# The read-out product as three rows of 22 numbers instead of 22 rows of three

## What was changed

The two matmuls of the read-out swap their sides: `in_sample` becomes the loaded weights and `neg_z` (or the broadcast sum) the moving side. The result in PSUM, the three tiles behind it and the output tensor are 3 by 22 and no longer 22 by 3, so the store has three rows of 88 bytes where it had 22 rows of 12 bytes. The host turns the output back.

```diff
-        e_y = sb("e_y", [ROWS, SPT])
-        d_y = sb("d_y", [ROWS, SPT])
-        y_out = sb("y_out", [ROWS, SPT])
+        e_y = sb("e_y", [SPT, ROWS])
+        d_y = sb("d_y", [SPT, ROWS])
+        y_out = sb("y_out", [SPT, ROWS])
...
-            act.activation(e_y[:], s_ps[0:ROWS, 0:SPT], ACT.Exp, scale=1.0 / P_SCALE, bias=neg_bf[0:ROWS, :]).then_inc(y_exp, 1)
+            act.activation(e_y[:], s_ps[0:SPT, 0:ROWS], ACT.Exp, scale=1.0 / P_SCALE, bias=neg_bf[0:SPT, :]).then_inc(y_exp, 1)
...
-            to = s_ps[0:ROWS, 0:SPT]
-            pe.matmul(to, neg_wfb_sum[:].to_broadcast([P, ROWS]), in_sample[:], start=True, stop=False)
+            to = s_ps[0:SPT, 0:ROWS]
+            pe.matmul(to, in_sample[:], neg_wfb_sum[:].to_broadcast([P, ROWS]), start=True, stop=False)
             pe.wait_ge(z_done, STREAMS)
-            pe.matmul(to, neg_z[:], in_sample[:], start=False, stop=True).then_inc(logits_ready, 1)
+            pe.matmul(to, in_sample[:], neg_z[:], start=False, stop=True).then_inc(logits_ready, 1)
...
-    out = nc.dram_tensor("out_y", (ROWS, SPT), _mybir.dt.float32, kind="ExternalOutput").ap()
+    out = nc.dram_tensor("out_y", (SPT, ROWS), _mybir.dt.float32, kind="ExternalOutput").ap()
```

More of the change, by code:

```diff
@@ L1098 @@
     kept = SPT * (ROWS - 1)
-    y = [_np.concatenate([core["out_y"][:-1].reshape(kept, 1), core["out_y"][-1, kept - SAMPLES:].reshape(-1, 1)])
-         for core in r.results]
+    by_tile = [_np.asarray(core["out_y"]).T for core in r.results]
+    y = [_np.concatenate([rows[:-1].reshape(kept, 1), rows[-1, kept - SAMPLES:].reshape(-1, 1)]) for rows in by_tile]
     return _np.concatenate(y, axis=0)
```

## What the kernel has to compute

```python
h = x                                    # 512 samples x 40 fields x 64
for (Wq, Wk, Wv, Wr, lnw, lnb), nu, nh in zip(layers, NUM_UNITS, NUM_HEADS):
    h = _mha(h, Wq, Wk, Wv, Wr, lnw, lnb, nh, nu)   # attention, residual, relu, layer norm: 128 wide
flat = h.reshape(h.shape[0], -1)
return jax.nn.sigmoid(flat @ Wf.T + bf)  # 512 x 1
```

## Where the time went without the edit

| | us |
|---|---|
| time, median of 2 runs (116.94 and 117.33) | 117.13 |
| the profiled execution's own time | 116.8 |
| its span on the slowest core | 115.0 |
| spans of the 8 cores | 112.6 to 115.0 |
| VectorE, TensorE busy on the slowest core | 104.7, 99.7 |

### Profiler output for the unedited kernel

How to read it: one execution, slowest core, us unless ns; L and a number is a source line. 1 busy time by engine, 2 the same in 40 slices (tenths; PEclk the granted TensorE clock), 3 DMA queues, 4 the chain that set the end, 5 groups by cost and what they waited for, 6 DMA issues and landing times. The chain is left out here.

```text
span 115.0 us, 3983 instructions; the slowest of 8 cores (112.6 to 115.0 us)
## 1 busy us (share of the span) xinstructions
PE 99.7 (87%) x1412; PEld 80.4 (70%) x1412; DVE 104.7 (91%) x356; ACT 93.5 (81%) x255; POOL 85.4 (74%) x145
## 2 busy tenths in 40 slices
PE   5797999999979999999999999999999988597000
PEld 0345576877959696888889897978798967576000
DVE  5657989999999999999999999999999999899930
ACT  5458998998999989999889899989898868389400
POOL 6820589599999998989596997879998473991900
PEclk9999999999999999999999999999999999999755
DMA  3998000000000000000000000000000000000000
GB/s 86 109 212 275 9 0 6 3 9 0 0 3 6 0 6 0 0 6 0 0 9 3 0 6 0 6 0 0 6 0 6 0 6 6 0 0 0 3 0 0
DMA packets 1435, 2.23 MB, mean 19 GB/s; under 512 B 336, under 2 KB 1032, under 8 KB 1416
## 3 DMA queue, kind: packets, MB, share of 16 engines
q1 hardware_dynamic: 1336, 1.90, 7.5%
q10 hardware_dynamic: 80, 0.09, 0.2%
HBM read 1.99 MB, written 0.00 MB: 17 GB/s over the span
## 5 line engine op out<-in xcount | busy, mean ns | idle before, releaser
L399 POOL TENSOR_TENSOR probs<-expd,rsum_own 120x480 f32<-120x480 f32 (+1 forms) x36 | 32.5, 925 | 1.4
L410 POOL TENSOR_TENSOR rstd<-var_eps,minus_half 120x4 f32<-120x4 f32 (+1 forms) x18 | 17.2, 957 | 7.5 <-ACT var_eps L555 7.4
L985 PE MATMUL s_ps<-y_hi,q_hi 128*128 128x80 f16 x198 | 21.2, 204 | 0.9 <-issue 0.7
L507 ACT ACTIVATE y_hi<-y_ps 128x480 f16<-128x480 f32 (+1 forms) x36 | 18.5, 541 | 4.2 <-PE y_ps L932 2.8
L985 PE MATMUL s_ps<-y_lo,q_hi 128*128 128x80 f16 x198 | 21.3, 204 | 0.0
L416 POOL TENSOR_SCALAR normed<-o_sb,neg_mean,rstd 120x128 f32<-120x128 f32 x44 | 19.3, 452 | 2.1 <-POOL rstd L410 2.1
L985 PEld LDWEIGHTS s_ps<-y_hi,q_hi 128*128 128x128 f16 x198 | 18.5, 101 | 2.6 <-ACT y_hi L507 2.0
L725 DVE TENSOR_TENSOR pt_lo<-pt_ps,pt_hi 120x480 f16<-120x480 f32 (+3 forms) x25 | 19.6, 805 | 0.7 <-ACT pt_hi L533 0.5
L682 DVE TENSOR_TENSOR y_lo<-y_ps,y_hi 128x480 f16<-128x480 f32 (+1 forms) x32 | 18.2, 603 | 1.7 <-ACT y_hi L507 1.7
L985 PEld LDWEIGHTS s_ps<-y_lo,q_hi 128*128 128x128 f16 x198 | 18.5, 101 | 0.3
L533 ACT ACTIVATE pt_hi<-pt_ps 120x480 f16<-120x480 f32 (+1 forms) x36 | 17.6, 554 | 0.0
(11 more groups left out here) (128 smaller groups left out, 304.2 us busy)
## 6 DMA issues: line engine op xcount, KB each, us to landing
w_in<-in_w SPq DMA_DIRECT2D x2, 256.0 KB, 5.9
x_t<-in_x SPq DMA_DIRECT2D x1, 420.0 KB, 6.7
x_t<-in_x SPq DMA_DIRECT2D x2, 120.0 KB, 4.1
x_t<-in_x SPq DMA_DIRECT2D x1, 240.0 KB, 5.5
read_out_in<-in_read_out SPq DMA_DIRECT2D x1, 180.5 KB, 7.2
w_qk_in<-in_w_qk SPq DMA_DIRECT2D x1, 128.0 KB, 2.7
w_vr_in<-in_w_vr SPq DMA_DIRECT2D x1, 128.0 KB, 4.9
x_t<-in_x ACTq DMA_DIRECT2D x1, 90.0 KB, 2.8
```

The lines of the kernel that those rows point to most:

```text
L399: pool.tensor_tensor(probs[:, half * TILES:half * TILES + nt, :, :], expd[:, k % 2, own, :].rearrange("p a (s f) -> p a s f", s=1).to_broa ...
L410: pool.tensor_tensor(rstd[:, k % NORM_BUFS, 0:nt], var_eps[:, k % 2, 0:nt], minus_half[:, 0:nt], ALU.pow).then_inc(rstd_done, 1)
L507: act.activation(y_hi[:, h, 0:cols], y_ps[:, h * 512:h * 512 + cols], ACT.Copy).then_inc(y_hi_copied, 1)
L985: ins = pe.matmul(s_ps[:, t * H * F:(t + 1) * H * F], xs, y, start=(s == 0 and m == 0), stop=(s == SPT - 1 and m == len(parts) - 1))
```

## A guess before measuring

The prediction took a serial tail on every core, mostly the wait for the store, to set the end. It summed 117.13 + 0.06 - 0.55 to about 116.6 us, with 115.4 to 117.4 in 8 of 10 cases.

## Measured

Faster: a run takes 0.73% less time than it did.

| | before | after |
|---|---|---|
| time, median (42 and 43 runs, us) | 116.72 | 114.79 |
| the profiled execution's own time (us) | 116.8 | 114.58 |
| its span on the slowest core (us) | 115.0 | 112.9 |
| spans of the 8 cores (us) | 112.6 to 115.0 | 111.9 to 112.9 |
| SyncE's wait for the store, by core (us) | 1.2 to 3.4 | 0.8 to 0.9 |

The ratio of after to before is 0.9927, with a 95% interval of 0.9902 to 0.9952: faster, by less than 2%. This ratio leaves out every run more than 1.5% above its kernel's fastest, which is one run of after (125.12 us, four cores at granted clocks of 0.82 to 0.88) but 25 of the 42 of before (above the same line lies the profiled execution, with its wait of 3.4 us), so it probably understates the gain. Over all runs the medians differ by 1.93 us, or 1.7%.

The account below looks back on a forecast made before the run.

Parts of the forecast that it names:

- serial tail: End of every core: product, exponential, addition, reciprocal, store, with no other work running; all of it sets the end.
- its larger part: Store at the kernel's end: SyncE waits 3.4 us on core 3, against 0.95 us from tail start to issue.
- the slowest core would gain most: Wait for the last store: the slowest core gains up to the 2.2 us between cores 3 and 6.
- the last of many receipts: Last store: a condition that SyncE's wait ends only when the last of many receipts has come.
- fewer rows mean fewer chances of a late one: Last store: three rows of 88 bytes for 22 of 12 make a late receipt rarer, gaining up to 2.2 us.
- lateness that belongs to the store as a whole: Last store, alternative: receipts are late whatever the number of rows, so nothing is gained; no chance of its own.
- cores that write near each other in time: Last store, alternative: lateness comes from cores writing near each other in time, so no gain; no chance of its own.
- A quarter of the 2.2 us between two cores: Wait for the last store: the gain taken, 0.55 us, from the 2.2 us between cores 3 and 6.
- the wider operations: Exponential, addition and reciprocal in the tail: 22 elements for 3 cost 0.02 us more each, 0.06 for three.
- the matmul pair: Two loads and two matmuls in the tail, sides swapped: 0.24 us before, little change, 0.05 us allowed either way.
- The way to the other side: Tail: receipts stay late, fewer DMA engines and wider instructions with a dear matmul add 0.1 to 0.2 us, giving 117.3.

## Review

### Why the prediction was right about the place and wrong about the reason

**The main cause.** The kernel became faster because its last store no longer writes 22 rows of 12 bytes end to end into DRAM. The wait for that store was 1.2 to 3.4 us by core and is 0.8 to 0.9 now. With the matmul as it was and the same 22 rows of 12 bytes, laid 512 bytes apart, the wait is 0.9 to 1.0 us and the time 115.1 us against 116.72: 1.62 of the 1.93 us between the medians before and after, from the layout alone. The three rows of 88 bytes still touch each other in two places; whether they are harmless because they are long or because they are few was not separated.

**Right: the place and the direction.** The prediction said that the end is a serial tail, that the store is its larger part, that its wait differs by core for the same 264 bytes, and that the slowest core would gain most. Its condition that the wait ends with the last of many receipts holds too: before, on the slowest core, 11 reports, one from each DMA engine that took part, arrive between 112.07 and 114.65 us, and SyncE goes on after the last. And the slowest core did gain most: in the two profiled executions the slowest core's span fell from 115.0 to 112.9 us and the shortest one's from 112.6 to 111.9.

**Wrong: the step from "the last of many receipts" to "fewer rows mean fewer chances of a late one".** The number of rows and of reporting engines is not the cause. The same 22 rows with the same 11 reports are waited for 1.0 us at most once the rows lie apart, and one engine with a single report, but 23 rows end to end, leaves a core at 3.8 us and the time at 116.78. Its alternatives, lateness that belongs to the store as a whole or to cores that write near each other in time, were to bring no gain, and the waits fell on every core. What the prediction did not think of is where the rows lie in DRAM: 66 writes of 4 bytes end to end, with the new order of the matmul in front, are waited for 6.9 to 13.4 us.

**Mis-sized: the gain in the wait.** A quarter of the 2.2 us between two cores, 0.55 us, was a guess for it. The wait on the slowest core fell by 2.5 us (3.4 to 0.9). The kernel's time fell by less, 1.93 us in the medians over all runs, since each kernel is as late as the core that is slowest for other reasons too: after the change the slowest core is the one that issues its store last, at 111.33 us, not one with a long wait. The measured 114.79 us lies below the forecast 116.6 and below the range from 115.4. The ratio 0.9927, taken of the 117.13 us from which the prediction started, makes 116.3 us, near the forecast; that nearness is luck, since the reason behind the 0.55 us was wrong.

**Mis-sized, small: the wider operations.** The prediction took 0.06 us more for three of them from the difference between a multiply-add over 128 columns (0.28 us) and the reciprocal over 3 (0.16 us), which are different operations. Exponential and addition agree (0.25 to 0.27 us, 0.16 to 0.17), the matmul pair too (0.24 to 0.23). The reciprocal did not: 0.16 to 0.28 us. The trace of before held the better rows, those of the kernel's other reciprocals, over 8 and 6 columns; below them are the last reciprocal and the addition in front of it (busy us, mean ns of one, idle before):

```profile
L710 DVE RECIPROCAL rsum<-ssum 120x8 f32<-120x8 f32 x12 | 2.2, 187 | 0.0
...
L710 DVE RECIPROCAL rsum<-ssum 120x6 f32<-120x6 f32 x6 | 1.1, 178 | 0.1
...
L857 DVE RECIPROCAL y_out<-d_y 22x3 f32<-22x3 f32 x1 | 0.2, 164 | 0.0
L855 DVE TENSOR_SCALAR d_y<-e_y 22x3 f32<-22x3 f32 x1 | 0.2, 157 | 0.6 <-ACT e_y L635 0.6
```

187 - 178 is 9 ns for two columns; 14 columns more than 8 make 187 + 63, 250 ns, an estimate much nearer to the 0.28 us than the prediction's 0.18.

**The way to the other side** was that three rows spread over fewer DMA engines and the wider operations cost 0.1 to 0.2 us with no gain in the wait. The wider operations did make the tail longer, by 0.13 us; fewer engines did no harm, as the wait is 0.8 to 0.9 us with three engines and 0.9 to 1.0 with 11 and the rows apart.

### What to carry to other kernels

When a store of a few hundred bytes ends a kernel, look at the wait for it on every core, not only at its issue: a wait that differs by core and goes on long after the packets have run is a reason to look at where the writes lie in DRAM. Leave a gap between short rows, or store few long ones; here that took 1.4 to 1.9 us of 117 off the medians (0.95 us with rows that begin at byte 8, 16 bytes apart), and a gap of 4 bytes between 12-byte rows did as much as one of 500. Take the price of a wider operation from rows of the same operation, since a further column cost a reciprocal 6 ns here and an addition under 1.

### What the runs showed of the hardware

- Short writes end to end in DRAM report late: 22 of 12 bytes 1.2 to 3.4 us, 66 of 4 bytes 6.9 to 13.4 us, though on the cores looked at their packets had all run within half a microsecond. At 16 bytes from start to start the same 22 writes report in 0.9 to 1.0 us (1.1 on one core where the first begins 8 bytes into the output). Why some cores wait more than twice as long as others for the same pattern was not tried.
- The shortest wait seen for any store here is 0.8 us, counted from the end of the 0.27 us that its issue took. "DMA: Bandwidth & Descriptors" of the Trainium skill, section "Latency and other measured facts", gives about 800 ns as the least round trip to HBM whatever the size; counted so, no store here came in below it.
- A reciprocal on VectorE cost 6 ns for each further column (from 164 ns at 3 to 278 at 22 in the kernel after), an addition under 1 ns (157 to 166). "VectorE: DVE Perf Modes" of the Trainium skill, section "First, the fixed hardware budget", says that a reciprocal runs as an iterated division with a repeat count of 8; a column that costs several times an addition's fits that.
